# Attention scores from two 64-row halves of the array, with row maxima and exponentials over two banks

### What is the reference?

```python
q = split_heads(layernorm(x) @ w_q.T + b_q)          # 16 heads of 8
k, v = split_heads(ctx @ w_k.T + b_k), split_heads(ctx @ w_v.T + b_v)
scores = einsum('bhqd,bhkd->bhqk', q, k) / sqrt(8)
scores = where(mask == 0, -1e9, scores)
attn = einsum('bhqk,bhkd->bhqd', softmax(scores), v)
x = x + tanh(g_xattn) * (attn @ w_out.T + b_out)
y = layernorm(x)
rw = weights of the two experts picked by softmax(y @ gate_w.T) + gate_b
ffn = sum_e rw[e] * expert_e(y) + shared_expert(y)   # expert: silu((y@w1+b1)*(y@w3+b3))@w2+b2
x = x + tanh(g_ffn) * ffn
```

### What was edited?

The stack holds heads 0 to 7 in rows 0 to 63 and heads 8 to 15 in rows 64 to 127. Products of the two groups alternate and write to two banks. The mask of 128 rows is added by four products of 64 rows, for which a copy with its halves exchanged is made by two transfers per batch (`swap_mask`). Row maxima and exponentials take both banks in one instruction, two per batch in place of four. No zero rows are left; only rows of ones remain, written by VectorE at the start; GpSimd writes none. The fills of the stack become six transfers per batch in place of three with half the bytes each, those of the maxima two in place of one.

```diff
-                row = 0
-                for n in (3, 2, 1):
-                    apart_qk = (2 * PARTS - n) * DK
-                    src = scratch[place(b), 0:2 * apart_qk].rearrange("(w r) x -> r w x", w=2)[0:n * DK]
-                    sp.dma_start(stack[row:row + n * DK, place(b)].rearrange("r w h t -> r w (h t)"), src)\
-                        .then_inc(s_stack[place(b)], 16)
-                    row += n * DK
+                for grp in range(2):
+                    heads = slice(grp * GROUP * P, (grp + 1) * GROUP * P)
+                    row = 64 * grp
+                    for n in (3, 2, 1):
+                        apart_qk = (2 * PARTS - n) * DK
+                        src = scratch[place(b), 0:2 * apart_qk].rearrange("(w r) x -> r w x", w=2)[0:n * DK, :, heads]
+                        sp.dma_start(stack[row:row + n * DK, place(b)].rearrange("r w h t -> r w (h t)"), src)\
+                            .then_inc(s_stack[place(b)], 16)
+                        row += n * DK
+
+            def swap_mask(b):
+
+                sp.wait_ge(s_mask, number(b) + 1)
+                for a in (0, 64):
+                    sp.dma_start(mask_swap[a:a + 64, place(b), :], mask_add[64 - a:128 - a, place(b), :])\
+                        .then_inc(s_swap[place(b)], 16)
 
             def fill_max_rows(b):
                 sp.wait_ge(s_c_t_sb, number(b) + 1)
-                sp.dma_start(stack[C_ROW:C_ROW + PARTS, place(b), 0], max_t[:, place(b, 2), :])\
-                    .then_inc(s_c_row[place(b)], 16)
+                for grp in range(2):
+                    row, part = 64 * grp + TERMS, PARTS * GROUP * grp
+                    sp.dma_start(stack[row:row + PARTS, place(b), 0], max_t[part:part + PARTS * GROUP, place(b, 2), :])\
+                        .then_inc(s_c_row[place(b)], 16)
...
                 if stack2:
                     fill_stacks(after(s, 2))
+                    swap_mask(after(s, 2))
...
             def exp(b, g):
-                act_e.wait_ge(s_shifted, 4 * number(b) + g + 1)
-                need(act_e, s_value, 4 * number(b) + g - 3)
-                act_e.activation(probs[:, g, :], prob_bank[g % 2][:, :], ACT.Exp).then_inc(s_exp, 1)
+                act_e.wait_ge(s_shifted, 2 * number(b) + g + 1)
+                need(act_e, s_value, 2 * number(b) + g - 1)
+                act_e.activation(probs[:, g], prob_banks[:, :, :], ACT.Exp).then_inc(s_exp, 1)
...
             def row_max(b, g):
-                dve.wait_ge(s_score, 4 * number(b) + g + 1)
+                dve.wait_ge(s_score, 2 * number(b) + g + 1)
...
-                dve.tensor_reduce(neg_max[:, place(b, 2), G * g:G * g + G],
-                                  score_bank[g % 2][:, :].rearrange("p (h k) -> p h k", h=G), AX.X, ALU.max,
+                m = neg_max[:, place(b, 2), :].rearrange("p (g h) -> p g h", g=2)
+                dve.tensor_reduce(m[:, :, G * g:G * g + G],
+                                  score_banks[:, :, :].rearrange("p g (h k) -> p g h k", h=G), AX.X, ALU.max,
                                   negate=True).then_inc(s_max, 1)
...
+            def add_mask(o, b, way):
+
+                cols_m = slice(way * P, (way + 1) * P)
+                for k, held in ((0, mask_add), (1, mask_swap)):
+                    for grp in range(2):
+                        rows_g = slice(64 * grp, 64 * grp + 64)
+                        mm = pe.matmul(o[:, grp, :].rearrange("p (n k) -> p n k", n=G), ident_bf[rows_g, k, :],
+                                       held[rows_g, place(b), cols_m].rearrange("p (n k) -> p n k", n=1)
+                                       .broadcast_to([64, G, P]), start=False, stop=k == 1, skip_group_check=True)
+                return mm
+
             def scores(b, g):
...
-                need(pe, s_max, 4 * number(b) + g - 1)
-                o = score_bank[g % 2]
+                    pe.wait_ge(s_swap[place(b)], 32 * used(b) + 32)
+                need(pe, s_max, 2 * number(b) + g)
                 for n in range(G):
-                    pe.matmul(o[:, n * P:(n + 1) * P], stack[0:C_ROW, place(b), 0, G * g + n, :],
-                              stack[0:C_ROW, place(b), 1, G * g + n, :], start=n == 0, stop=False,
-                              skip_group_check=True)
-                pe.matmul(o[:, :].rearrange("p (n k) -> p n k", n=G), ident_bf[:],
-                          mask_add[:, place(b), 0:P].rearrange("p (n k) -> p n k", n=1).broadcast_to([P, G, P]),
-                          start=False, stop=True, skip_group_check=True).then_inc(s_score, 1)
+                    for grp in range(2):
+                        rows_g = slice(64 * grp, 64 * grp + QROWS)
+                        pe.matmul(score_banks[:, grp, n * P:(n + 1) * P], stack[rows_g, place(b), 0, G * g + n, :],
+                                  stack[rows_g, place(b), 1, G * g + n, :], start=n == 0, stop=False,
+                                  skip_group_check=True)
+                add_mask(score_banks, b, 0).then_inc(s_score, 1)
```

More of the change, by code:

```diff
@@ L50 @@
 TERMS = 6 * DK
-C_ROW = 96
+HALVES = 2
+GROUP = H // 2
+QROWS = TERMS
+TROWS = TERMS + 3
 PARTS = 3
@@ L81, in sems @@
             return [sem(f"{name}{k}") for k in range(n)]
-        bank = [ctx.enter_context(nc.psum_tensor(f"bank{k}", [P, 512], F32)) for k in range(8)]
-        score_bank, prob_bank = bank[0:2], bank[2:4]
+        score_banks = ctx.enter_context(nc.psum_tensor("score_banks", [P, 2, 512], F32))
+        prob_banks = ctx.enter_context(nc.psum_tensor("prob_banks", [P, 2, 512], F32))
+        bank = [None] * 4 + [ctx.enter_context(nc.psum_tensor(f"bank{k}", [P, 512], F32)) for k in range(4, 8)]
         value_bank, turn_bank, in_bank, out_bank = bank[4:8]
-        z1_bank, z3_bank, y_bank, yt_bank = [*bank[0:2], value_bank], [*bank[2:4], in_bank], bank[5], bank[7]
+        z1_bank = [score_banks[:, 0, :], score_banks[:, 1, :], value_bank[:, :]]
+        z3_bank = [prob_banks[:, 0, :], prob_banks[:, 1, :], in_bank[:, :]]
+        y_bank, yt_bank = bank[5], bank[7]
         w_sb = sb("w_sb", [P, 4 * D])
@@ L94, in build @@
         ident_sb = sb("ident_sb", [P, P])
-        ident_bf = sb("ident_bf", [P, P], BF16)
+        ident_bf = sb("ident_bf", [P, 2, P], BF16)
         we_in = sb("we_in", [P, 2, 3, WSLICE])
@@ L108, in build @@
         mask_add = sb("mask_add", [P, RING, 2 * P], BF16)
-        stack = sb("stack", [P, RING, 2, H, P], BF16)
+        mask_swap = sb("mask_swap", [P, RING, 2 * P], BF16)
+        stack = sb("stack", [P, RING, 2, GROUP, P], BF16)
         v_one = sb("v_one", [P, RING, H, 32])
@@ L125, in build @@
         max_t = sb("max_t", [PARTS * H, 2, P], BF16)
-        probs = sb("probs", [P, 4, G * P])
+        probs = sb("probs", [P, 2, 2, G * P])
         values = sb("values", [P, G * P])
@@ L183, in build @@
         s_mask = sem("s_mask")
+        s_swap = sems("s_swap", RING)
         s_xbias = sem("s_xbias")
@@ L366, in store_parts @@
                 apart(sp)
-                need(sp, s_stack[place(b)], 48 * used(b))
+                need(sp, s_stack[place(b)], 96 * used(b))
                 sp.dma_start(scratch[place(b), 0:2 * PARTS * DK].rearrange("(n d) (h t) -> (d h) n t", d=DK, h=H),
@@ L403, in _ @@
             load_weights((0, 0))
-            def padded(n):
-                sp.wait_ge(s_pad_q, 2 * n)
-                sp.wait_ge(s_pad_k, 3 * n)
             store_parts((0, 0))
-            padded(1)
+            sp.wait_ge(s_pad_k, 2 * RING)
             fill_stacks((0, 0))
+            swap_mask((0, 0))
             store_parts((0, 1))
-            padded(2)
+            swap_mask((0, 1))
             store_parts((0, 2))
@@ L481, in _ @@
         def _(pool):
[L482 to L488, removed]
             pool.memset(half[:], -0.5).then_inc(s_half, 1)
@@ L516, in cut_max @@
             def cut_max(b):
-                pool.wait_ge(s_max, 4 * number(b) + 4)
+                pool.wait_ge(s_max, 2 * number(b) + 2)
                 need(pool, s_c_t, number(b))
-                m = neg_max[:, place(b, 2), :]
+                m = neg_max[:, place(b, 2), :].rearrange("p (g h) -> p g h", g=2)
+                parts = max_parts[:].rearrange("p (g c h) -> p g c h", g=2, c=PARTS)
+                rest = max_rest[:].rearrange("p (g h) -> p g h", g=2)
                 apart(pool)
-                pool.tensor_copy(max_parts[:, 0:H], m).then_inc(s_c1, 1)
+                pool.tensor_copy(parts[:, :, 0, :], m).then_inc(s_c1, 1)
                 pool.wait_ge(s_c1, number(b) + 1)
-                pool.tensor_tensor(max_rest[:], m, max_parts[:, 0:H], ALU.subtract).then_inc(s_crest, 1)
+                pool.tensor_tensor(rest, m, parts[:, :, 0, :], ALU.subtract).then_inc(s_crest, 1)
                 pool.wait_ge(s_crest, number(b) + 1)
                 apart(pool)
-                pool.tensor_copy(max_parts[:, H:2 * H], max_rest[:]).then_inc(s_c2, 1)
+                pool.tensor_copy(parts[:, :, 1, :], rest).then_inc(s_c2, 1)
```

(121 more changed lines are left out.)

10 lines of the change are left out of this document (2 added, 8 removed).

### What did one profiled run look like?

One profiled execution on the slowest core, in us unless ns is written; L12 is line 12 of the kernel. 1 busy time (PEld: TensorE's weight loads), 2 busy tenths in 40 slices (PEclk: granted clock), 3 DMA queues, 4 the chain that ended last, 5 costly groups with the idle time before them and its releaser, 6 DMA issues.

```text
span 293.4 us, 7166 instructions
## 1 busy us (share of the span) xinstructions
PE 249.8 (85%) x1972; PEld 181.5 (62%) x1972; DVE 214.5 (73%) x443; ACT 191.8 (65%) x428; POOL 153.3 (52%) x258
## 2 busy tenths in 40 slices
PE   0555899898989988899888869969999999999993
PEld 0332566655656655566554648747888788888862
DVE  6784668787787878778875478896776776776763
ACT  2321566566777656677555669966877888878781
POOL 6696245555555456655422256451576367726670
PEclk9999999999999999999997999997999999999999
DMA  5354675657666655665510298222434344334401
GB/s 149 101 86 77 115 137 117 134 102 117 105 138 136 125 122 99 110 109 102 95 35 4 36 148 143 77 69 80 106 120 128 81 132 143 96 83 131 134 1 36
DMA packets 36387, 29.76 MB, mean 101 GB/s; under 512 B 22608, under 2 KB 29008, under 8 KB 36368
## 3 DMA queue, kind: packets, MB, share of 16 engines
q1 hardware_dynamic: 36304, 29.47, 47.4%
q10 hardware_dynamic: 64, 0.07, 0.1%
HBM read 25.07 MB, written 4.26 MB: 100 GB/s over the span
## 4 chain that ended last, share of the span: by engine, by line
PE 47%; DVE 15%; DMA 14%; issue 8%; POOL 7%; ACT 4%; SPq 2%; DVEq 1%; POOLq 0%; ACTq 0%
DMA stack<-parts_scratch 9%; PE bank L1253 7%; PE bank L1255 7%; PE bank L1254 7%; PE bank L1100 4%; PE bank L1270 3%; PE bank L1263 3%; PE bank L1264 3%; DMA parts_scratch<-qk_parts 3%; PE bank L1103 3%; DVE qk_parts L839 3%; POOL rstd L538 3%; DVE xn L886 2%; PE bank L1114 2%; PE bank L1117 2%
## 5 line engine op out<-in xcount | busy, mean ns | idle before, releaser
L603 POOL TENSOR_TENSOR hid_lo<-hid,hid_hi 128x512 fp32r<-128x512 f32 x44 | 63.5, 1444 | 53.1 <-ACT hid_hi L774 53.0
L1024 DVE SCALAR_TENSOR_TENSOR z<-bank,ecols_sb,z 128x512 f32<-128x512 f32 x52 | 39.0, 750 | 28.6 <-ACT z L763 23.6
L763 ACT ACTIVATE z<-bank,ecols_sb 128x512 f32<-128x512 f32 x52 | 35.6, 685 | 17.3 <-PE bank L1255 16.8
L853 DVE TENSOR_REDUCE neg_max<-bank 128x4 f32<-128x512 f32 x64 | 41.5, 684 | 7.4 <-PE bank L1103 7.3
L1253 PE MATMUL bank<-x_hi,we_hi 128*128 (+1 forms) x104 | 42.5, 409 | 0.0
L1255 PE MATMUL bank<-x_hi,we_lo 128*128 (+1 forms) x104 | 41.7, 401 | 0.0
L1254 PE MATMUL bank<-x_lo,we_hi 128*128 (+1 forms) x104 | 41.5, 399 | 0.0
L658 ACT ACTIVATE probs<-bank 128x512 f32<-128x512 f32 x64 | 36.7, 598 | 3.9 <-PE bank L1117 2.9
L1100 PE MATMUL bank<-stack 96*128 96x128 bf16 x256 | 26.9, 231 | 11.4 <-DMA stack<-parts_scratch 7.4
L774 ACT ACTIVATE hid_hi<-hid 128x512 fp32r<-128x512 f32 x52 | 32.4, 623 | 5.0 <-DVE hid L1041 5.0
L1041 DVE SCALAR_TENSOR_TENSOR hid<-act,ecols_sb,weight_rows 128x512 f32<-128x512 f32 x44 | 34.1, 774 | 2.1 <-DMA weight_rows<-routing_scratch 1.5
(11 more groups left out here) (113 smaller groups left out, 494.6 us busy)
## 6 DMA issues: line engine op xcount, KB each, us to landing
weight_rows<-routing_scratch SPq DMA_DIRECT2D x16, 256.0 KB, 3.6
parts_scratch<-qk_parts SPq DMA_DIRECT2D x16, 192.0 KB, 2.3
stack<-parts_scratch SPq DMA_DIRECT2D x16, 192.0 KB
we_in<-experts SPq DMA_DIRECT2D x16, 156.0 KB, 4.8
xin<-xc SPq DMA_DIRECT2D x16, 128.0 KB, 2.2
mask_in<-mk SPq DMA_DIRECT2D x16, 128.0 KB, 2.2
stack<-parts_scratch SPq DMA_DIRECT2D x16, 128.0 KB
weight_rows<-routing_scratch SPq DMA_DIRECT2D x8, 224.0 KB, 3.1
```

The lines of the kernel that those rows point to most:

```text
L603: pool.tensor_tensor(hid_lo[:, deep(m)], hid[:, twin(m)], hid_hi[:, deep(m)], ALU.subtract)\
L763: act_e.activation(z3[:, twin(m)], z3_bank[twin(m)][:, :], ACT.Identity, bias=ecols_sb[:, 1, m:m + 1]).then_inc(s_z3_sb, 1)
L853: dve.tensor_reduce(neg_max[:, place(b, 2), G * g:G * g + G], score_bank[g % 2][:, :].rearrange("p (h k) -> p h k", h=G), AX.X, ALU.max, n ...
L1024: dve.scalar_tensor_tensor(z[:, twin(m)], z1_bank[twin(m)][:, :], ecols_sb[:, 0, m:m + 1], z3[:, twin(m)], ALU.add, ALU.mult).then_inc(s_z, 1)
```

### How long did it take before?

| | |
|---|---|
| time, median of 3 runs | 296.05 us (294.5 to 297.79) |
| span of the profiled execution | 293.4 us |
| PE busy | 249.8 us (85%) |
| DVE busy | 214.5 us (73%) |
| ACT busy | 191.8 us (65%) |
| POOL busy | 153.3 us (52%) |
| 60 to 90 us: PE, DVE, ACT, POOL busy of 30 us | 26.59, 24.15, 19.39, 17.23 |
| the same stretch: DMA share, GB/s | 0.61, 112 |
| 200 to 293 us: PE busy of 93 us | 88.23 |

### Faster or slower?

Run time went up by 2.2%.

| | before | changed |
|---|---|---|
| median, first call | 295.27 us (4 runs, 293.32 to 297.79) | 301.53 us (4 runs, 300.26 to 305.04) |
| median, second call | 294.64 us (13 runs, 292.9 to 297.91) | 301.57 us (4 runs, 297.26 to 305.05) |
| ratio to before | | 1.0222 (95%: 1.0168 to 1.0277), then 1.0247 (1.0139 to 1.0355) |
| span of the profiled execution | 293.4 us | 300.5 us, in the second call 295.5 us |

The kernel is slower by 2.2 to 2.5%, about 6.5 us. Medians are over all runs; ratios, and means of the clock further down, leave out runs over 1.5% above the fastest of their kernel. The experts' work is the same in both, and most of the time is lost before it: in the first trace 5.3 of 7.1 us, in the second all 2.1 us.

What follows compares the result with a forecast made beforehand. The prediction took a ring of waits over two batches in the attention stage, with no engine full, as the bound. It summed 296 + 5 (13 batches at +0.4 us) - 1 (start) = 300 us, range 291 to 310.

Steps and rivals of the forecast that it cites:

- the pairing of banks a gain: Row maxima in the attention stage: one instruction over both banks saves perhaps 0.1 us of a pair's 1.29 us.
- the ring: Attention stage: waits from VectorE's cut of q and k through DRAM, stack and scores to row maxima, covering two batches.
- the second scores wait for the whole pair: Attention scores: named as a cost against the savings; net on the ring still 0.1 to 0.2 us less per batch.
- the stack 1 to 1.3 us late: Stack fills and swaps: ready that much later if half the added issue time hides; 0.5 to 0.65 us per batch.
- The forecast wait: Attention stage: scores wait for later stack fills and swap transfers, 0.5 to 0.65 us per batch.
- the halves work side by side: TensorE's scores: eight products take the time of four, saving about 0.2 us per eight heads.
- the start: Ahead of the loop: GpSimd loses its zero fills, 1.95 us; later first fills eat half: about -1 us.
- The way to be faster: Later fills hide wholly behind the queue: 0.25 us per batch plus 1.5 us at the start, 291 us.
- The 308 us for halves that do not overlap: TensorE's products: if the two array halves do not overlap, the kernel takes 308 us or more.

Runs made afterwards that it cites:

- second call: The changed kernel measured again without any edit, beside the kernel before: 301.57 us, ratio 1.0247 (1.0139 to 1.0355).
- second trace: Profiled run of the changed kernel measured again without any edit: span 295.5 us at a mean granted clock of 0.994.

### Why was the prediction right in size and wrong in its main reason?

The forecast was 300 us, slower, and the kernel took 301.5. The sum came out near by luck: it gave the pairing of banks a gain where it cost, and the transfers a larger cost than they had, and the two errors cancelled.

**The cause.** The main cause is the pairing of banks. With the banks paired, TensorE's step in the order that goes with it and everything else as before, the kernel was 3.3% slower (304.66 us against 294.27), more than the full change. There are four banks for scores, two for each way. Used one by one they were two buffers: TensorE filled one while VectorE or ScalarE emptied the other. Read by one instruction over both, they are one buffer, and each engine waits for the other. VectorE's idle time ahead of the row maxima rose from 7.4 us to 16.9 in the changed kernel and to 23.6 with the pairing alone; TensorE's wait for them between 37 and 125 us rose from 1.3 to 6.9 and to 7.4 us. Whether the paired row maxima or the paired exponentials cost more was not told apart.

**The step that failed.** The prediction said that the ring would be 0.1 to 0.2 us shorter per batch, as eight products overlap and one row maximum replaces two; that the second scores wait for the whole pair was named, and set off as if it cost less than was saved. In the traces the row maxima of one batch, first start to last end, went from 2.98 to 3.37 us, and to 3.59 with the pairing alone; the pace from batch 6 to 15 went from 8.53 us per batch to 8.62 and 8.89. What an instruction over two banks saves is small (1.22 us for what a pair did in 1.29), what it takes away is the overlap (0.44 us of VectorE idle per batch, and 1.28 us from the start of one maximum to TensorE's next products).

**The second step that failed.** The prediction charged the loss to transfers: the stack 1 to 1.3 us late, 0.5 to 0.65 us in each of 13 batches, 6.5 to 8.5 us. The kernel before, given six fills, two swaps and two transfers of maxima, took 1.0011 times as long (0.9965 to 1.0057), at most 1.7 us more. Issue time did grow: the fills from 1.08 to 2.17 us as forecast, the maxima from 0.81 to 1.59, and the swaps took 1.17 where 0.7 was forecast. But between 37 and 125 us SyncE had waited 39.3 us for others, and it used that time. TensorE's waits for transfers there fell from 4.8 to 1.9 us. The forecast wait did show in a few batches: in the changed kernel's trace at a mean clock of 0.994 the chain of waits runs through SyncE's issues from 36 to 64 us, and the four batches from 2 to 6 took 36.10 us, 1.6 more than four at the later pace of 8.62 us. Without the swaps, masks added over the whole array, they took 34.86.

**Right:** the halves work side by side. In the changed kernel the masks begin 0.23 us after the first of eight products (85.08 to 85.31); over the whole array eight took 0.46 us. The two pairs of masks start 0.22 us apart (85.31 to 85.53), as forecast. Behind paired banks, the 64-row products with the lighter start win back about 1% (1.0327 to 1.022 and 1.025, with intervals that touch). But a change between half and whole array costs about 0.1 us: with the stack in halves, whole masks and no pairing the kernel was 2.2% slower. In the changed kernel the gap after the last mask shows it (85.53 plus 0.22 us, next product at 85.84).

**Right, as a net of two parts:** the start. The row maxima of batch 1 began at 27.14 us instead of 28.27, the forecast 1 us; GpSimd's fills are gone. But the pairing is in that number: with it alone they began at 29.52, and with the stack in halves and no pairing at 25.96.

**Two figures without a basis.** The way to be faster took 0.25 us per batch where the prediction's own sum had 0.1 to 0.2 us, which makes 292 to 293 us and not 291. The 308 us for halves that do not overlap were worked out from nothing that it shows.

**Left out:** the clock. In one trace of the changed kernel it stood at half between 62.5 and 69.5 us, after TensorE had waited 1.43 us for a swapped mask, and from batch 4 to batch 6 it took 3.1 us more than in the second trace. With the pairing alone it fell too, from 57.5 to 64 us, after a wait of 1.48 us for the stack. Over runs the mean was 0.976 after and 0.983 before, which by estimate is 1 to 2 us of the loss: 6.5 us measured against 4.4 us between two runs at 0.994. Whether the longer waits of the changed kernel cause the lower mean was not isolated.

### What carries over to other kernels?

PSUM is the memory that TensorE writes its products to, and banks are its parts. Before you merge two instructions that read two PSUM banks into one, ask who refills the first bank while the second is read. Here the merge saved 0.07 us per pair of row maxima and cost the overlap of filling and reading. The Trainium skill warns in TensorEngine Tiling (Array Packing), PSUM Bottleneck, that tiling speeds up TensorE but not the emptying of PSUM; the traces agree, with 0.23 us saved on eight products beside a row maximum of 1.22 us that did not shrink. And count how often a sequence changes between half and whole array: here products in halves that alternated with whole-array masks cost 2.2%, and only those that ran in pairs, eight products and four masks together, gave time back. And when a queue's issue time doubles, look at how much idle time its engine has left: here 39.3 us fell to 9.1, and for a few batches that engine set the pace.

### What did the runs show of the hardware?

- Two products on the upper and lower 64 rows, writing to two banks, run at the same time: eight in 0.23 us, against 0.46 us over 96 rows of the whole array.
- A change between products of 48 and of 128 rows costs about 0.1 us each way (0.33 us from four products to the mask, against 0.24).
- Splitting the three fills of a batch (384 KB) into six, with two swaps and a second transfer of maxima, cost the kernel before 0.1% (at most 0.6%), though these three take SyncE 4.9 us of a batch in the changed kernel (2.17, 1.17 and 1.59 us).
- In the changed kernel's first trace the granted clock fell to half for 7 us after TensorE had waited 1.43 us, with the pairing alone for 6.5 us after 1.48 us. In the changed kernel's second trace, where waits for the swapped masks were 0.8 us at most, it did not fall there; nor did it before the change, where TensorE's longest wait for the stack was 1.4 us.
